# LayerNorm inverse roots by Newton steps on VectorE in place of ScalarE's root

## The edit

A function `newton` on VectorE makes the inverse root from the variance: a first guess from the bits of the number, then three Newton steps, in four parts (0 to 3) of three operations each, spread over the steps. ScalarE's root, with VectorE's reciprocal, stays for the rows of the first image's first LayerNorm (in `start`) and for the last quarter of rows (in `finish`).

```diff
@@ ScalarE, group and finish
-                    if kind == "root" and j == 1:
-                        root(2 * im + 4, 0 if more else N, N + 2 * QN)
-                    if kind == "logits" and j == 8:
-                        root(2 * im + 3, N + 2 * QN, 2 * N)
-                    if kind == "last" and j == 4:
-                        root(2 * im + 5, N + 2 * QN, N + 3 * QN)
...
-                root(2 * B + 4, N + 3 * QN, 2 * N)
+                root(KT, N + 3 * QN, 2 * N)
@@ VectorE
+            def newton(a, b, part):
+
+                r, t, v = inv[:, a:b], sd[:, a:b], var[:, a:b]
+                if part == 0:
+                    ln.then(dve.tensor_scalar(t.bitcast(I32), v.bitcast(I32), 1, None, ALU.arith_shift_right))
+                    ln.did(dve.tensor_scalar(r.bitcast(I32), t.bitcast(I32), -1, 0x5F3759DF, ALU.mult, ALU.add))
+                    ln.then(dve.tensor_scalar(v, v, -0.5, None, ALU.mult))
+                    return
+                ln.then(dve.tensor_tensor(t, r, r, ALU.mult))
+                ln.then(dve.tensor_tensor(t, t, v, ALU.mult))
+                ln.then(dve.scalar_tensor_tensor(out=r, in0=t, scalar=1.5, in1=r, op0=ALU.add, op1=ALU.mult))
@@ VectorE, between: norm
-                    if j == 11:
-                        dve.sem_inc(var_ready, 1)
+                    if j == 12:
+                        newton(0 if more else N, N + 2 * QN, 0)
+                    if j == 13:
+                        newton(0 if more else N, N + 2 * QN, 1)
                 elif kind == "root":
-                    if j == 3:
-                        ln_inverse(2 * im + 4, 0 if more else N, N + 2 * QN)
+                    if j in (1, 2):
+                        newton(0 if more else N, N + 2 * QN, 1 + j)
@@ VectorE, between: last
-                        if kind == "last":
-                            dve.sem_inc(var_ready, 1)
-                    if kind == "last" and j == 6:
-                        ln_inverse(2 * im + 5, N + 2 * QN, N + 3 * QN)
+                    if kind == "last" and j == 4:
+                        for part in range(4):
+                            newton(N + 2 * QN, N + 3 * QN, part)
                         ln_scale(im, 1, 2)
@@ VectorE, between: logits
-                        dve.sem_inc(var_ready, 1)
+                    if j == 8:
+                        newton(N + 2 * QN, 2 * N, 0)
+                        newton(N + 2 * QN, 2 * N, 1)
                     if j == 9:
-                        ln_inverse(2 * im + 3, N + 2 * QN, 2 * N)
+                        newton(N + 2 * QN, 2 * N, 2)
+                        newton(N + 2 * QN, 2 * N, 3)
                         ln_scale(im - 1, 1, 2)
                         ln_scale(im - 1, 1, 3)
@@ VectorE, finish
-                ln_inverse(2 * B + 4, N + 3 * QN, 2 * N)
+                ln_inverse(KT, N + 3 * QN, 2 * N)
```

## The computation

```python
def _layernorm(x, axis=-1, eps=1e-05):
    m = jnp.mean(x, axis=axis, keepdims=True)
    v = jnp.var(x, axis=axis, keepdims=True)
    return (x - m) / jnp.sqrt(v + eps)
...
    h = _L0_tok_ref(x, ...)                           # 4 images, 4096 rows of 64 each
    h = h + _L0_attn_ref(_layernorm(h, axis=-1), ...) # softmax(q k^T / 8) v for every row
    h = h + _L0_ffn_ref(_layernorm(h, axis=-1), ...)  # argmax over 8 experts, two products, 5120 places each
    return h
```

## Where the time went without the edit

| | before |
|---|---|
| time, median of 3 runs | 1732.21 us (1728.57 to 1735.07) |
| profiled execution, its own time | 1729.86 us |
| its span | 1728.1 us |
| TensorE (PE) busy | 1498.0 us, 87% |
| VectorE (DVE) busy | 1202.3 us, 70% |
| ScalarE (ACT) busy | 697.7 us, 40% |
| GpSimd (POOL) busy | 502.4 us, 29% |
| from 200 to 1430 us: PE, DVE, ACT busy | 1191.67, 882.17, 566.17 us |
| loads of ScalarE's function table for the root (L922), for the exponential (L990) | 9, 9 |

### Profiler output for the unedited kernel

One profiled execution on the slowest core, in us unless ns is written; L12 is line 12 of the kernel. 1 busy time (PEld: TensorE's weight loads), 2 busy tenths in 40 slices (PEclk: granted clock), 3 DMA queues, 4 the chain that ended last, 5 costly groups with the idle time before them and its releaser, 6 DMA issues. The chain is left out here.

```text
span 1728.1 us, 21943 instructions
## 1 busy us (share of the span) xinstructions
PE 1498.0 (87%) x8011; PEld 679.1 (39%) x8011; DVE 1202.3 (70%) x1865; ACT 697.7 (40%) x790; POOL 502.4 (29%) x462
## 2 busy tenths in 40 slices
PE   4569999999999999999999999999999991388771
PEld 2234444444444443444444434444444340134330
DVE  5877788866688777667788876675667613298772
ACT  1124444453444445434444444444444450133330
POOL 4611222001033350010333501016000003477776
PEclk9569999999999999999999999999999995699996
DMA  8100000100000020000000000000000001123220
GB/s 299 49 1 1 1 0 15 37 1 1 25 12 10 10 67 4 1 1 25 8 8 7 15 1 1 1 29 24 1 1 1 1 1 43 58 78 85 70 70 2
DMA packets 26613, 45.90 MB, mean 27 GB/s; under 512 B 13280, under 2 KB 14773, under 8 KB 24972
## 3 DMA queue, kind: packets, MB, share of 16 engines
q1 hardware_dynamic: 17056, 35.71, 6.8%
q0 software_dynamic: 9216, 8.78, 1.7%
q10 hardware_dynamic: 236, 0.01, 0.0%
HBM read 20.87 MB, written 28.61 MB: 29 GB/s over the span
## 5 line engine op out<-in xcount | busy, mean ns | idle before, releaser
L1237 DVE TENSOR_REDUCE mx<-ps_sa 128x2 f32<-128x1024 f32 x512 | 621.9, 1223 | 263.0 <-PE ps_sa L629 246.7
L990 ACT ACTIVATE p<-ps_sa 128x1024 f32<-128x1024 f32 x512 | 523.9, 1023 | 660.6 <-PE ps_sa L811 657.8
L730 PE MATMUL ps_o<-p,xn 128*64 128x512 f32 x2048 | 558.2, 624 | 0.5 <-ACT oT L942 0.3
L503 POOL DMA_INDIRECT slots_x<-xw,put_at x128 | 129.2, 1009 | 514.5 <-DVE put_at L1340 481.5
L803 PE MATMUL ps_sa<-q,xT 64*128 64x512 f32 x1024 | 254.5, 493 | 14.8 <-ACT p L990 13.0
L629 PE MATMUL ps_sa<-xT,q 64*128 64x512 f32 x1024 | 216.4, 419 | 17.5 <-DVE mx L1237 14.6
L803 PEld LDWEIGHTS ps_sa<-q,xT 64*128 64x128 f32 x1024 | 96.3, 185 | 290.8 <-ACT p L990 256.8
L811 PE MATMUL ps_sa<-q,xT 64*128 64x512 f32 x1024 | 207.6, 401 | 0.0
L805 PE MATMUL ps_sa<-q,xT 64*128 64x512 f32 x1024 | 204.9, 396 | 0.0
L578 POOL DMA_INDIRECT out<-p,add_at x160 | 165.3, 1033 | 67.7 <-issue 44.9
L730 PEld LDWEIGHTS ps_o<-p,xn 128*64 128x64 f32 x2048 | 102.1, 135 | 185.6 <-issue 178.0
(11 more groups left out here) (175 smaller groups left out, 1274.3 us busy)
## 6 DMA issues: line engine op xcount, KB each, us to landing
slots_x<-h SPq DMA_DIRECT2D x16, 650.0 KB, 8.0
xm<-slots_x SPq DMA_DIRECT2D x40, 260.0 KB, 2.7
xh<-in_x SPq DMA_DIRECT2D x8, 528.0 KB
xc<-in_x SPq DMA_DIRECT2D x8, 512.0 KB
out<-h SPq DMA_DIRECT2D x4, 1024.0 KB, 4.2
out<-p,add_at POOLq DMA_INDIRECT x160
slots_x<-xw,put_at POOLq DMA_INDIRECT x128, 2.2
xn<-in_L_ffn_w SPq DMA_DIRECT2D x24, 64.0 KB
```

The lines of the kernel that those rows point to most:

```text
L503: pool.indirect_dma_start(slots_x, bass.IndirectOffsetOnAxis(ap=at, axis=0), rows, None, bounds_check=E * CAP - 1, oob_is_err=False).then_ ...
L730: mm = pe.matmul(ps_o[D * i:D * (i + 1), :], xn[:, t // G % 2, 2 * j + i, :], p32[:, j % R32, i * 512:(i + 1) * 512], start=(j == 0), stop ...
L990: act.activation(p32[:, j % R32, :], ps_s[:, 2 * (j % SB):2 * (j % SB) + 2, :], ACT.Exp, scale=SCALE).then_inc(p_ready, 1)
L1237: dve.tensor_reduce(mx[:, a % QT, 2 * (a // QT):2 * (a // QT) + 2], a_pair(base + p), AX.X, ALU.max).then_inc(a_used, 2)
```

## A guess before measuring

TensorE, busy about 97% of the time in the attention stage, sets the pace. From 1732.21 us, 6.6 us of root-group waits go and 2 us of logits-group cost come, -4.6 us: 1727.5 us, range 1721 to 1733.5.

## Measured

New time over old: 0.9958, so close to no change.

The kernel with the change takes 1726.49 us (median of 8 runs, 1721.51 to 1731.28); the kernel before, beside it, takes 1733.01 us (median of 8). The ratio is 0.9958, with a 95% interval of 0.9942 to 0.9974: 7.3 us faster, between 4.5 and 10.1 us. The profiled execution after is the fastest of its eight (1721.51 us, span 1719.5 us); the two spans differ by 8.6 us.

A forecast was written before the change was run, and what follows sets the result against it.

The forecast's parts named there:

- The loads in the root groups: Four root groups: TensorE waits 1.66 us for the exponential behind two table loads; removing these waits gains 6.6 us.
- the sum: Attention stage: 6.6 us gained in the root groups less 2 us charged in the logits groups, -4.6 us.
- The other four roots: Three logits groups and the last group: loads lie beside other waits or work, so removing them gives almost nothing.
- Newton steps in the norm, root and last groups: Norm and root groups: three operations a step fit in VectorE's 0.9 us idle time; no cost charged, last included.
- Newton steps in the logits groups: Three logits groups: six operations ahead of the scalings end these about 1 us later; 0.7 us a group, 2 us charged.
- The way to the other side: Logits groups: new stall lowers the clock again, each loses 3 us, about 1735 us; slower by over 0.5%: chance 0.04.

## Afterwards

### Why the prediction was right, and where its terms were off

**The loads in the root groups: right in mechanism, short in size.** The prediction said that in four places ScalarE's two table loads of 1.28 us stand ahead of an exponential for which TensorE waits, 4 x 1.66 = 6.6 us. These waits are the main cause of the measured gain of 7.3 us: with the two loads alone put back there, by a root that nobody reads, the kernel took 1732.66 us, the time of the kernel before within its interval (ratio 0.9989 to 1.0014), and the four groups grew by 6.75 us. The Trainium skill, "ScalarE: Activation LUTs", section "What ACT_TABLE_LOAD costs", puts a switch of the table at about 1.28 us for the load and 1.38 us for a drain. The trace agrees on the load (1283 ns each) and not on the drain: in the kernel before, an exponential that ended at 351.88 us was followed by load, root, load and the next exponential at 354.75 us, 2.87 us in all, of which the loads and the root take 2.80 us. The measurement decides: two switches cost 2.6 us of ScalarE's time here. The step grew by only 1.7 us because without the loads ScalarE sits idle for 1.11 us there, until its scores are ready.

**What the sum left out: the clock behind those waits.** In two of the four root groups of the profiled kernel before, the granted clock fell to 0.50 behind the wait, and these groups gained 3.2 and 3.3 us instead of 1.7 us: 3.1 us more than the waits. The prediction put nothing down for the clock behind these waits and gave no reason; the row it showed is of the first image's root group, where the clock stayed at 1.00. With the loads put back in the root groups none of the four showed a fall; with Newton steps in the logits groups alone two did. So this part of the gain comes in some executions and not in others. With Newton steps in the norm and root groups alone, the kernel took 1719.03 us and was 13 us faster than before; the waits are 6.7 us of that, the falls behind them 3.1 us in the one profile of the kernel before, and the rest is not seen.

**The other four roots: right.** The prediction said that the loads in the logits groups and the last one are hidden. With such loads put back there the kernel took 1724.91 us against 1726.49 us with the whole change, and the logits groups were as long as without them, within 0.05 us.

**Newton steps in the norm, root and last groups: right.** Three operations of 0.20 to 0.21 us fit in VectorE's gap with 0.34 us left over, and the root groups lost nothing by them. With ScalarE's root kept in the last group alone, the kernel took 1726.12 us, no different from the 1726.49 us of the whole change.

**Newton steps in the logits groups: the term was mis-sized.** The prediction charged 2 us for three groups, because six operations ahead of the scalings end them about 1 us later. The profiled groups say 1.05 us against the kernel before and 1.4 us between the two kernels that differ in it: 0.4 to 0.5 us a group, with a new wait of 0.24 us of the transposes. That is the price where the clock falls behind the old stall of 1.45 us, as it does in all of these groups (granted clock 0.50 for about 3 us): the slowed TensorE then comes late to the transposes itself (with ScalarE's root 27.4 us into the group, and 26.3 us where the clock stayed full). Where the clock stays full, the price is higher. With the loads put back in the root groups and Newton steps in the logits groups, the third logits group shows this (first a stretch: its length, busy time and instructions of PE, PEld, DVE, ACT, POOL, granted clock, DMA share, GB/s; then the transposes):

```profile
1139.50:1142.25 2.75, 1.67 (x10) 0.39 (x6) 2.52 (x8) 1.02 (x1) 0.00 (x0) 1.00 0.00 0
1142.75 1.09 PE L671 MATMUL ps_m<-ident,xw 128*64 128x128 f32 x16 [1.58 <-DVE xw L1171]
```

With Newton steps in the norm and root groups alone, so with ScalarE's root in the logits groups, the second logits group shows:

```profile
798.50:801.25 2.75, 2.53 (x22) 1.37 (x22) 2.72 (x5) 1.34 (x2) 0.00 (x0) 1.00 0.00 0
800.91 1.04 PE L670 MATMUL ps_m<-ident,xw 128*64 128x128 f32 x16
```

The transposes wait 1.58 us for VectorE with the steps and not at all without them, and the groups took 45.29 us and 43.81 us: 1.5 us a group, which would be 4.5 us in three. The medians say 5.6 us: with the root kept on ScalarE in these groups the kernel took 1720.51 us, with Newton steps in them and ScalarE's root in the last group only, 1726.12 us. The profiles of these two kernels show 1.4 us of it. How often the clock stayed full in the executions without a profile is not known, and the profiled execution with ScalarE's root kept, which lies at its kernel's median, shows the fall in all three groups. So where the rest goes stays open.

That a sum of -4.6 us met a measured -7.3 us is therefore in part luck: a gain of 6.6 us was charged where the root groups' part alone gave 13 us, and a cost of 2 us where the medians say 5.6 us, and the two errors partly cancelled.

**The way to the other side did not come.** The prediction named a new stall in the logits groups that lowers the clock once more. The new wait is 0.24 or 0.25 us in the three groups, and the clock behind it is full. A fall also costs less than the 3 us that the prediction put on one: 1.5 to 1.6 us in the root groups, 1.2 us in the logits groups with ScalarE's root (44.97 us with it, 43.81 and 43.78 us without). In these stretches of the kernel after (columns: stretch, length, busy time and instructions of PE, PEld, DVE, ACT, POOL, granted clock, DMA share, GB/s) the second and third show the fall behind the old stall of 1.45 us, and the fourth holds the new wait:

```profile
452.40:455.00 2.60, 1.17 (x8) 0.72 (x9) 2.48 (x4) 1.02 (x1) 0.00 (x0) 1.00 0.33 136
455.00:457.70 2.70, 2.68 (x10) 0.91 (x12) 2.58 (x4) 0.00 (x0) 0.00 (x0) 0.64 0.00 0
457.70:460.40 2.70, 2.70 (x14) 1.15 (x12) 2.34 (x8) 1.02 (x1) 0.00 (x0) 0.73 0.00 0
460.40:465.00 4.60, 4.36 (x40) 2.36 (x38) 4.32 (x11) 1.75 (x3) 0.00 (x0) 1.00 0.01 4
```

### What to carry to other kernels

A switch of ScalarE's function table costs what it adds to the longest wait where it stands, not what it lasts: of eight pairs of loads of the same length four cost 1.7 us each and four nothing, so price each place by the wait of the pacing engine there. Move only the work that pays: the pieces in the root groups alone made the kernel 13 us faster, and with the hidden ones moved too it was 7.3 us faster. The engine that took those was the one that TensorE already waits for in that place, which shows as a new wait of 0.24 us, or of 1.58 us where the clock stayed full; the whole of the loss is not explained. A fall of the clock can hide such a cost, so price a piece also in an instance without one. When a wait of TensorE goes, look also at the clock behind it, in every instance of the wait and not in one.

### What the runs showed of the hardware

Behind waits of the same length TensorE's clock sometimes fell and sometimes did not: of the twelve root groups with a wait of about 1.6 us (kernel before, loads put back, Newton in the logits groups alone) four show a fall, and each of these was 1.5 to 1.6 us longer than its like.

Falls differ in length too, and in places that no kernel here changed. In each of the three keys groups (the group between root and logits) TensorE waits for VectorE, about 1.1 us and then about 2 us in most, and its granted clock falls. It stood at 0.50 for about 3 us in groups that took 46.4 us, for about 7 us in one that took 47.69 us, and for about 14 us in one that took 49.16 us. The three together took 139.2 us in the profiled execution with the whole change, the fastest of its eight, 142.7 us with the loads put back in the root groups, and 143.2 us with Newton steps in the norm and root groups alone, whose profiled execution (1723.56 us) is the slowest of five. The twenty groups of the attention stage other than the first and the root, keys and logits groups took 791.9 to 792.4 us together in all eight kernels.

The falls behind the root waits cannot be why the kernel after, which has no such waits, has its median 5 us above its profiled execution (1726.49 against 1721.51 us). Longer falls in the keys groups may be; no run shows it, since each kernel has the profile of one execution.
